# Cross-attention on eight cores: constants made on the chip, x in 4608-byte rows, output weights loaded late, and the last chunk's text and image keys in the two halves of the array

## The chip, the cores and the metric

The kernel runs on all 8 cores of one Trainium2 chip, one program per core, and each core computes two of the sixteen batch elements. Nothing is exchanged between cores. A core has a matrix engine (TensorE, PE in the profile, with its weight loads as PEld), three other compute engines (VectorE or DVE, ScalarE or ACT, GpSimd or POOL) and a queue engine (SyncE or SP) that issues transfers; ACT issues a few too. The metric is the time on the device of the slowest core, in microseconds (us).

## What is computed

Twenty heads of width 16 attend from 128 tokens of `x` (width 320) to 128 context tokens (width 512). The context is split into four groups of 77 (text), 4 (object), 4 (others) and 43 (image) tokens. Each group has its own key and value weights and its own softmax; the four results are added, projected, and added to bias and `x`.

```python
q = heads(x @ to_q_w)
def sdpa(q, k, v):
    return softmax(q @ k.T / 4) @ v
h_txt = sdpa(q, heads(c[:, 0:77] @ to_k_w), heads(c[:, 0:77] @ to_v_w))
h_obj = sdpa(q, heads(c[:, 77:81] @ to_k_object_w), heads(c[:, 77:81] @ to_v_object_w))
h_oth = sdpa(q, heads(c[:, 81:85] @ to_k_others_w), heads(c[:, 81:85] @ to_v_others_w))
h_ip = sdpa(q, heads(c[:, 85:128] @ to_k_ip_w), heads(c[:, 85:128] @ to_v_ip_w))
out = merge(h_txt + h_obj + h_oth + h_ip) @ to_out_w + to_out_b + x
```

## The kernel before

All is fp32, with every engine's instructions and all waits on semaphores written out by hand. A core holds all its data in SBUF; the order of instructions on each engine is the order in the source. An fp32 matmul stands in the trace as two instructions.

**Loads.** SP issues in this order: two thirds of `xq` (x transposed, with the query weights beside it, 2304-byte rows, L215 and L216), the context `cc` (L217), the large key weights `wk` for text and image in two parts each (L219, L220), the small groups' key weights `wks` (L222), the value weights `wv` and `wvs` (L224, L226), and the output weights `wo` in four transfers (L228, L230). Later, behind waits, come the copies of values between partitions (L232 to L236), two copies of `v_small` (L240), then `xn` and `bias` (L241, L242) and at last the results (L245). ACT issues the last third of `xq` (L574) and `const`, 60 columns of constants for 128 rows (L575).

**Projection stage.** TensorE starts with `N_WARM` = 38 matmuls on zeros (L439), then projects the queries (`project_queries`, L251) over the three parts of `xq` in the order 0, 2, 1, transposes the group table `g_pad` (`turn_groups`, L265) and the queries (`turn_queries`, L260). `ident`, `half_of`, `g_pad`, `sum_of` and `sel_v` are built by DVE and POOL from `const` (L671 to L679, L730 to L737).

**Keys.** The 320 key columns are ordered into three chunks of 128, 128 and 64. The weights are put into that order in `wkh` by copies: the upper two of four contraction steps by ACT (L556), the lower two by DVE (L665), and the last chunk by POOL (L742), which writes its 64 columns twice (the twin), so that chunk 2 comes out in both halves of the 128 partitions. `text_keys(c)` for three chunks is followed by `image_keys(c)` for three chunks (L291, L300), into the same PSUM columns. DVE then writes each chunk twice into `kx`, times `half_of` plus the group's indicator (`keys_out`, L612). The small groups follow: `small_part` with `wks` in four 32-column strips (L271), `small_keys` (L306), `small_keys_out` (L620).

**Values, scores, softmax, output.** `values_a`, `small_part` with `wvs` (L271), `values_b` (L318 and three of L323 side by side in four column strips per step) and `small_sums` (L330) alternate with the score matmuls (L335). Row maxima go back into the padded queries; transposed scores (L342) carry them, ACT exponentiates (L566), sums, inverses and the division follow. `scores_and_turned(1, 4)` is the first to read `kx` of chunk 2 from partitions 64 to 127. `output_of_last` (L430) is the first to need `wo`; POOL adds `xn` and `bias` into `xb` (L753), and DVE adds that to the output (`result`, L659).

The waits on which the order of the key stage rests:

```python
def wait_for_weights(g, k, c):
    if c == 2:
        pe.wait_ge(wk_last, 2 * (g + 1))
    else:
        pe.wait_ge((wk_upper, wk_lower)[k // 2], 2 * g + c + 1)
```

Of the kernel before, what the change touches and what calls it, by code (L numbers as in the profile page):

```python
# [32 lines left out]
N_WARM = 38  # L33
# [33 lines left out]
def build(nc, xq_d, xn_d, cc_d, wk_d, wks_d, wv_d, wvs_d, wo_d, bo_d, const_d, krow_d, out_d):  # L67
    ctx = ExitStack()
    with ctx:
        def sb(name, shape, dt=F32):  # L70
            return ctx.enter_context(nc.sbuf_tensor(name, shape, dt))

        def sem(name):
            return ctx.enter_context(nc.semaphore(name))

        xq = [sb(f"xq{k}", [XC[k], T2 + C]) for k in range(3)]
# [4 lines left out]
        wkh = [sb(f"wkh{g}", [128, KC, NC * 128]) for g in range(2)]  # L81
# [6 lines left out]
        const = sb("const", [128, N_CONST])  # L88
        id_block, id_in, sel_k, half, group_of, is_small = (const[:, CONST_AT[n]:CONST_AT[n + 1]] for n in range(6))
# [37 lines left out]
        x_in = [sem(f"x_in{k}") for k in range(3)]  # L127
# [5 lines left out]
        c_in, w_o, xn_in, bias_in, const_in = (sem(n) for n in ("c_in", "w_o", "xn_in", "bias_in", "const_in"))  # L133
# [9 lines left out]
        k_done, kx_out, ks_done, ks_out, k_small = (sem(n) for n in ("k_done", "kx_out", "ks_done", "ks_out", "k_small"))  # L143
# [69 lines left out]
        @block.sync  # L213
        def _(sp):
            sp.dma_start(xq[0][:, :], xq_d[0:128]).then_inc(x_in[0], 16)  # L215
            sp.dma_start(xq[1][:, :], xq_d[128:256]).then_inc(x_in[1], 16)  # L216
            sp.dma_start(cc[:, :], cc_d).then_inc(c_in, 16)  # L217
            for g in range(2):
                sp.dma_start(wk[g][:, 0:KC * 128], wk_d[g][:, 0:KC * 128]).then_inc(w_k_half[g], 16)  # L219
                sp.dma_start(wk[g][:, KC * 128:], wk_d[g][:, KC * 128:]).then_inc(w_k[g], 16)  # L220
            for g in range(2):
                sp.dma_start(wks[:, g, :, :], wks_d[g]).then_inc(w_ks[g], 16)  # L222
            for g in range(2):
                sp.dma_start(wv[g][:, :, :], wv_d[g]).then_inc(w_v[g], 16)  # L224
            for g in range(2):
                sp.dma_start(wvs[:, g, :, :], wvs_d[g]).then_inc(w_vs[g], 16)  # L226
            for c in range(2):
                sp.dma_start(wo[:, c, :], wo_d[0:256].rearrange("(i c d) n -> c i d n", c=2, d=HD)[c]).then_inc(w_o, 16)  # L228
            for b in range(B):
                sp.dma_start(wo[b * 64:b * 64 + XC[2], 2, :], wo_d[256:C]).then_inc(w_o, 16)  # L230
            sp.wait_ge(va_out, 2)
            sp.dma_start(v_all[0:N_A - N_TXT, 1, :], v_a[N_TXT:N_A, :]).then_inc(v_in[1], 16)  # L232
            sp.wait_ge(vb_out, 1)
            for b in range(B):
                sp.dma_start(v_all[N_TXT:N_BIG, b, :], v_b[TOK + b * N_IP:TOK + (b + 1) * N_IP, :]).then_inc(v_in[b], 16)
            sp.dma_start(v_all[N_A - N_TXT:N_TXT, 1, :], v_b[0:N_LEFT, :]).then_inc(v_in[1], 16)  # L236
            sp.wait_ge(cleared, 1)
            sp.wait_ge(small_out, 1)
            for b in range(B):
                sp.dma_start(v_pad[N_BIG:S, b, :, :], v_small[b * TOK:b * TOK + N_SML, :, :]).then_inc(v_small_in[b], 16)  # L240
            sp.dma_start(xn[:, :, :], xn_d).then_inc(xn_in, 16)  # L241
            sp.dma_start(bias[:, :], bo_d.partition_broadcast(128)).then_inc(bias_in, 16)  # L242
            for b in range(B):
                sp.wait_ge(res_done, b + 1)
                sp.dma_start(out_d[b], res[:, b, :]).then_inc(stored, 16)  # L245
            sp.wait_ge(stored, 16 * B)

        @block.tensor
        def _(pe):
            def project_queries(k, b):  # L250
                mm = nc.tensor.matmul(ps_o[:, b, 0:C], xq[k][:, b * S:(b + 1) * S], xq[k][:, T2:T2 + C],  # L251
                                      start=(k == 0), stop=(k == 1))
                if k == 1:
                    mm.then_inc(q_done[b], 1)
# [20 lines left out]
            def key_columns(c, first, n):  # L275
                return ps_k[:, c * T2:(c + 1) * T2].rearrange("p (b t) -> p b t", b=B)[:, :, first:first + n]

            def k_weights(g, k, c):
                return wkh[g][:, k, c * 128:(c + 1) * 128]

            def wait_for_weights(g, k, c):
                if c == 2:
                    pe.wait_ge(wk_last, 2 * (g + 1))
                else:
                    pe.wait_ge((wk_upper, wk_lower)[k // 2], 2 * g + c + 1)
# [186 lines left out]
            pe.wait_ge(kx_out, 2 * NC + 2)  # L472
# [17 lines left out]
            turn_maxima(1)  # L490
            scores_and_turned(1, 4)
# [46 lines left out]
        def _(act):  # L538
# [35 lines left out]
            act.dma_start(xq[2][:, :], xq_d[256:C]).then_inc(x_in[2], 16)  # L574
            act.dma_start(const[:, :], const_d).then_inc(const_in, 16)  # L575
# [9 lines left out]
            turned_out(2)  # L585
            act.wait_ge(va_done, 1)
# [21 lines left out]
        def _(dve):  # L608
            def keys_out(c):
                dve.wait_ge(k_done, max(c + 1, 2))  # L610
                for e in range(2):
                    nc.vector.scalar_tensor_tensor(kx[:, e, c, :, 0:N_BIG],  # L612
                                                   ps_k[:, c * T2:(c + 1) * T2].rearrange("p (b t) -> p b t", b=B)[:, :, 0:N_BIG],
                                                   half_of[:, e:e + 1], view(ind[e], (0, B), (1, N_BIG)),
                                                   ALU.mult, ALU.add).then_inc(kx_out, 1)

# [62 lines left out]
            nc.vector.tensor_reduce(half_of[:, :], view(id_block, (1, 2), (2, 4)), AX_X, ALU.add).then_inc(half_set, 1)  # L679
# [143 lines left out]
```

## Time and profile before

| | us |
|---|---|
| three runs | 53.32, 57.17, 57.56; median 57.17 |
| the profiled execution | 53.06 |
| its span, slowest of 8 cores (range) | 51.3 (50.5 to 51.3) |
| PE / PEld busy | 45.4 / 33.2 |
| DVE / ACT / POOL busy | 26.5 / 15.6 / 9.1 |
| read from HBM | 7.52 MB |

The span runs from the first to the last instruction of one core; the profiled execution's own time also holds what lies before and after it. Busy time of PE is modelled, as matmuls are pipelined, so a wait can stand inside it; starts of instructions are recorded. An idle time is put down to what ended it.

### The profile page before, as it was taken

To read this page: it belongs to the slowest core of one execution; us is meant where nothing else is said; L and a number is where in the kernel's file an instruction comes from. 1 tells how busy PE (TensorE), PEld (TensorE's weight loads), DVE (VectorE), ACT (ScalarE), POOL (GpSimd) and SP (SyncE) were. 2 spreads that over 40 slices of the span, in tenths; PEclk is the share of its full clock that TensorE was granted. 3 is DMA by queue.
4 is the path that set the end of the run, shared out by engine and by line. 5 is a ranking of instruction groups with operands and counts; after the bars stand their busy time and mean duration, and the time that the engine had idled before them with its cause. 6 is when DMAs were issued, how large, how long until landed. Compare 5 with 4: busy or idle time off the path is not lost.

```text
span 51.3 us, 1426 instructions; the slowest of 8 cores (50.5 to 51.3 us)
## 1 busy us (share of the span) xinstructions
PE 45.4 (89%) x618; PEld 33.2 (65%) x618; DVE 26.5 (52%) x56; ACT 15.6 (31%) x29; POOL 9.1 (18%) x22
## 2 busy tenths in 40 slices
PE   2999999979999999999979999789999869999800
PEld 2999635679999547677814348668878637758300
DVE  1940030296081991349589212914279896791520
ACT  0180000494800008000913034899680020223000
POOL 5900040029083000000000000003125900000000
PEclk9999999999999999999999999999999999999999
DMA  0399899998999999897522000236730000000042
GB/s 0 59 324 211 183 269 332 280 316 306 297 367 308 332 332 344 304 380 259 175 93 87 1 0 4 26 60 74 235 142 6 0 0 13 0 0 13 0 150 106
DMA packets 3323, 8.19 MB, mean 160 GB/s; under 512 B 514, under 2 KB 1445, under 8 KB 3317
## 3 DMA queue, kind: packets, MB, share of 16 engines
q1 hardware_dynamic: 3093, 7.92, 51.0%
q10 hardware_dynamic: 224, 0.18, 1.6%
q8 instruction: 5, 0.08, 0.6%
q14 instruction: 1, 0.01, 0.1%
HBM read 7.52 MB, written 0.33 MB: 153 GB/s over the span
## 4 chain that ended last, share of the span: by engine, by line
PE 38%; DMA 37%; SPq 13%; DVE 4%; issue 2%; ACT 1%
DMA wvs<-in_wvs 37%; PE ps_t L433 5%; PE ps_o L402 4%; PE ps_s L412 4%; PE ps_p L318 4%; SPq L224 2%; SPq L222 2%; SPq L220 2%; DVE q_pad L631 2%; PE ps_p L393 2%; PE ps_t L402 2%; PE ps_s L342 2%; PE ps_t L335 2%; PE ps_o L393 2%; PE ps_t L393 2%
## 5 line engine op out<-in xcount | busy, mean ns | idle before, releaser
L748 POOL COPY v_pad<-v_all 120x128 f32<-120x128 f32 (+1 forms) x6 | 1.4, 275 | 21.5 <-DMA v_all<-v_b 21.5
L439 PE MATMUL ps_s<-zeros 128*128 128x128 bf16 x38 | 4.2, 313 | 1.0 <-DVE zeros L667 1.0
L251 PE MATMUL ps_o<-xq 128*128 128x320 f32 (+1 forms) x12 | 4.8, 548 | 0.0
L439 PEld LDWEIGHTS ps_s<-zeros 128*128 128x128 bf16 x38 | 4.0, 149 | 1.0 <-DVE zeros L667 1.0
L742 POOL COPY wkh<-wk 128x256 f32<-128x256 f32 x4 | 3.3, 849 | 4.8 <-DMA wk<-in_wk 4.8
L251 PEld LDWEIGHTS ps_o<-xq 128*128 128x128 f32 (+1 forms) x12 | 2.6, 237 | 1.9 <-issue 1.5
L631 DVE TENSOR_REDUCE q_pad<-ps_s 128x8 f32<-128x616 f32 (+1 forms) x4 | 2.4, 654 | 2.1 <-PE ps_o L335 1.3
L291 PE MATMUL ps_t<-cc,wkh 128*128 128x154 f32 x24 | 3.4, 299 | 0.0
L665 DVE COPY wkh<-wk 128x256 f32<-128x256 f32 x4 | 2.3, 621 | 1.8 <-DMA wk<-in_wk 1.8
L291 PEld LDWEIGHTS ps_t<-cc,wkh 128*128 128x128 f32 x24 | 3.2, 190 | 0.1
L631 DVE TENSOR_REDUCE q_pad<-ps_t 128x8 f32<-128x616 f32 (+1 forms) x4 | 2.4, 652 | 1.0 <-PE ps_t L335 1.0
L612 DVE SCALAR_TENSOR_TENSOR kx<-ps_t,half_of,spread_of 128x240 f32<-128x240 f32 x6 | 2.3, 461 | 1.1 <-PE ps_t L300 1.1
L300 PE MATMUL ps_t<-cc,wkh 128*128 128x96 f32 x24 | 2.8, 274 | 0.0
L556 ACT ACTIVATE wkh<-wk 128x256 f32<-128x256 f32 x4 | 2.5, 664 | 1.0 <-DMA wk<-in_wk 1.0
L300 PEld LDWEIGHTS ps_t<-cc,wkh 128*128 128x128 f32 x24 | 2.8, 192 | 0.0
L433 PE MATMUL ps_t<-wo,oT 128*128 128x320 f32 x8 | 2.7, 458 | 0.0
L311 PE MATMUL ps_p<-wv,cc 128*128 128x320 f32 x8 | 2.7, 456 | 0.0
L572 ACT ACTIVATE oT<-ps_s 128x128 f32<-128x128 f32 x4 | 1.1, 278 | 4.6 <-PE ps_s L412 4.6
L566 ACT ACTIVATE pT<-ps_s 128x1024 f32<-128x1024 f32 x2 | 2.0, 1025 | 1.1 <-PE ps_p L342 0.6
L335 PEld LDWEIGHTS ps_s<-kx,qs 32*128 32x128 f32 x32 | 2.0, 186 | 0.6 <-issue 0.6
L402 PEld LDWEIGHTS ps_o<-rz,spread_of 32*128 32x128 f32 x32 | 2.0, 186 | 0.6 <-issue 0.4
L672 DVE TENSOR_TENSOR ident<-const 128x128 f32<-128x128 f32 x1 | 0.3, 293 | 3.9 <-DMA const<-in_const 3.9
(110 smaller groups left out, 96.2 us busy)
## 6 DMA issues: line engine op xcount, KB each, us to landing
wks<-in_wks SPq DMA_DIRECT2D x2, 640.0 KB, 11.9
wv<-in_wv SPq DMA_DIRECT2D x2, 640.0 KB, 14.6
wvs<-in_wvs SPq DMA_DIRECT2D x2, 640.0 KB, 17.7
wk<-in_wk SPq DMA_DIRECT2D x2, 384.0 KB, 9.6
xq<-in_xq SPq DMA_DIRECT2D x2, 288.0 KB, 4.4
cc<-in_cc SPq DMA_DIRECT2D x1, 512.0 KB, 7.6
wk<-in_wk SPq DMA_DIRECT2D x2, 256.0 KB, 8.8
wo<-in_wo SPq DMA_DIRECT2D x2, 160.0 KB
```

The costliest lines, as they stand in the source:

```text
L251: mm = nc.tensor.matmul(ps_o[:, b, 0:C], xq[k][:, b * S:(b + 1) * S], xq[k][:, T2:T2 + C], start=(k == 0), stop=(k == 1))
L291: nc.tensor.matmul(key_columns(c, 0, N_TXT), k_weights(0, k, c), cT[:, k, 0:B * N_TXT].rearrange("p (b t) -> p b t", b=B), start=(k == 0), ...
L300: mm = nc.tensor.matmul(key_columns(c, N_TXT, WIDE), k_weights(1, k, c), keys, start=(k == 0), stop=(k == KC - 1))
L311: mm = nc.tensor.matmul(ps_p[:, 1, 0:C], cT[:, k, 0:N_A], wv[0][:, k, :], start=(k == 0), stop=(k == KC - 1))
L335: return nc.tensor.matmul(scores_at(n)[:, j, i * S:(i + 1) * S], qs[c][strip_of(n, j), i, :], kx[strip_of(n, j), e, c, b, :], start=True, ...
L393: mm = nc.tensor.matmul(sums_at(c)[strip_of(n, j), 0:S], sum_of[:, i, :], pT[:, n, j, i, :], start=(i == 0), stop=(i == EB - 1))
L402: mm = nc.tensor.matmul(spread_at(n)[:, j, i * S:(i + 1) * S], spread_of[rows, i, :], rz[rows, c, :], start=True, stop=True)
L433: mm = nc.tensor.matmul(outputs_of(b), oT[:, c, b, :], wo[:, c, :], start=False, stop=(c == 0))
L439: nc.tensor.matmul(ps_s[:, 0, 0:128], zeros[:, :], zeros[:, :], start=True, stop=True)
L556: nc.scalar.activation(to, of, ACT.Copy).then_inc(wk_upper, 1)
L631: nc.vector.tensor_reduce(view(q_pad[:, first + g:], (STRIP, 2), (Q_B, EB), (1, 1)), src[:, :, k0:k1], AX_X, ALU.max, negate=True)
L742: nc.gpsimd.tensor_copy(to, of).then_inc(wk_last, 1)
```

## The change

Four things are changed together.

- `const` is no longer loaded. POOL makes `from_key` (steps at the group borders) and `ident` with memsets and `affine_select`; DVE derives the group table, `id_block`, `sel_k` and `half_of` from them with a subtraction and reductions.
- `xq` parts 0 and 1 are one transfer of 128 rows of 4608 bytes (partition p gets input rows 2p and 2p + 1). The projection takes ACT's part first, then the pair. `N_WARM` is 44.
- The four `wo` transfers are issued after the `v_small` copies, ahead of `xn` and `bias`.
- The last chunk's keys: `text_keys` and `image_keys` run for two chunks, and `last_keys` puts the text keys (64 columns, PSUM partitions 0 to 63) and the image keys (partitions 64 to 127) side by side. POOL copies the last chunk's weights once instead of twice. DVE evicts it with four instructions, the image keys from partitions 64 to 127 into 0 to 63; ACT copies the result into partitions 64 to 127 (the twin).

```diff
-N_WARM = 38
+N_WARM = 44
...
+        xq_pair = sb("xq_pair", [128, 2, T2 + C])
+        xq_rest = sb("xq_rest", [XC[2], T2 + C])
+        xq = [xq_pair[:, 0, :], xq_pair[:, 1, :], xq_rest[:, :]]
...
-            sp.dma_start(xq[0][:, :], xq_d[0:128]).then_inc(x_in[0], 16)
-            sp.dma_start(xq[1][:, :], xq_d[128:256]).then_inc(x_in[1], 16)
+            sp.dma_start(xq_pair[:, :, :], xq_d[0:256].rearrange("(p k) n -> p k n", k=2)).then_inc(x_in[0], 16)
...
-            for c in range(2):
-                sp.dma_start(wo[:, c, :], wo_d[0:256].rearrange("(i c d) n -> c i d n", c=2, d=HD)[c]).then_inc(w_o, 16)
-            for b in range(B):
-                sp.dma_start(wo[b * 64:b * 64 + XC[2], 2, :], wo_d[256:C]).then_inc(w_o, 16)
             sp.wait_ge(va_out, 2)
...
                 sp.dma_start(v_pad[N_BIG:S, b, :, :], v_small[b * TOK:b * TOK + N_SML, :, :]).then_inc(v_small_in[b], 16)
+            for c in range(2):
+                sp.dma_start(wo[:, c, :], wo_d[0:256].rearrange("(i c d) n -> c i d n", c=2, d=HD)[c]).then_inc(w_o, 16)
+            for b in range(B):
+                sp.dma_start(wo[b * 64:b * 64 + XC[2], 2, :], wo_d[256:C]).then_inc(w_o, 16)
             sp.dma_start(xn[:, :, :], xn_d).then_inc(xn_in, 16)
...
+            def last_keys():
+
+                pe.wait_ge(wk_last, 2)
+                text = ps_k[0:XC[2], 2 * T2:3 * T2].rearrange("p (b t) -> p b t", b=B)[:, :, 0:N_TXT]
+                image = ps_k[64:64 + XC[2], 2 * T2:3 * T2].rearrange("p (b t) -> p b t", b=B)[:, :, N_TXT:N_BIG]
+                for k in range(KC):
+                    nc.tensor.matmul(text, wkh[0][:, k, 256:C], cT[:, k, 0:B * N_TXT].rearrange("p (b t) -> p b t", b=B),
+                                     start=(k == 0), stop=(k == KC - 1))
+                    mm = nc.tensor.matmul(image, wkh[1][:, k, 256:C],
+                                          cT[:, k, B * N_TXT:C_W].rearrange("p (b t) -> p b t", b=B),
+                                          start=(k == 0), stop=(k == KC - 1))
+                mm.then_inc(k_done, 1)
...
-            for k in (0, 2, 1):
-                pe.wait_ge(x_in[k], 16)
+            for k in (2, 0, 1):
+                pe.wait_ge(x_in[k // 2], 16)
...
-            for c in range(NC):
+            for c in range(2):
                 text_keys(c)
-            for c in range(NC):
+            for c in range(2):
                 image_keys(c)
+            last_keys()
...
+            pe.wait_ge(twin_out, 1)
             scores_and_turned(1, 4)
...
-            act.dma_start(xq[2][:, :], xq_d[256:C]).then_inc(x_in[2], 16)
-            act.dma_start(const[:, :], const_d).then_inc(const_in, 16)
+            act.dma_start(xq_rest[:, :], xq_d[256:C]).then_inc(x_in[1], 16)
...
             turned_out(2)
+            act.wait_ge(kx_out, 8)
+            for e in range(2):
+                copied = nc.scalar.activation(kx[64:128, e, 2, :, 0:N_BIG], kx[0:64, e, 2, :, 0:N_BIG], ACT.Copy)
+            copied.then_inc(twin_out, 1)
...
+            def last_keys_out():
+
+                dve.wait_ge(k_done, 3)
+                for e in range(2):
+                    for rows, first, n in ((slice(0, 64), 0, N_TXT), (slice(64, 128), N_TXT, N_IP)):
+                        nc.vector.scalar_tensor_tensor(kx[0:XC[2], e, 2, :, first:first + n],
+                                                       ps_k[rows, 2 * T2:3 * T2].rearrange("p (b t) -> p b t", b=B)[:, :, first:first + n],
+                                                       half_of[rows, e:e + 1], view(ind[e][rows, first:], (0, B), (1, n)),
+                                                       ALU.mult, ALU.add).then_inc(kx_out, 1)
...
-            dve.wait_ge(const_in, 16)
-            nc.vector.tensor_tensor(ident[:, :].rearrange("p (a b) -> p a b", b=ID),
...
+            dve.wait_ge(from_key_set, 3)
+            nc.vector.tensor_tensor(group_of, from_key[:, 0:G], from_key[:, 1:G + 1], ALU.subtract).then_inc(group_set, 1)
...
+            dve.wait_ge(ident_set, 1)
+            nc.vector.tensor_reduce(id_block[:, :], ident[:, :].rearrange("p (a b) -> p a b", b=ID), AX_X,
+                                    ALU.add).then_inc(block_set, 1)
+            nc.vector.tensor_reduce(sel_k, view(ident[:, 0:], (1, B * N_SML), (TOK, KC)), AX_X, ALU.add).then_inc(block_set, 1)
+            dve.wait_ge(block_set, 2)
+            nc.vector.tensor_reduce(half_of[:, :], view(id_block[:, 0:], (1, 2), (2, 4)), AX_X, ALU.add).then_inc(half_set, 1)
...
+            nc.gpsimd.memset(from_key[:, :], 1.0).then_inc(key_ones, 1)
+            nc.gpsimd.memset(ident[:, :], 1.0).then_inc(ones_set, 1)
+            pool.wait_ge(key_ones, 1)
+            nc.gpsimd.affine_select(out=from_key[:, 1:2], in_=from_key[:, 1:2], pattern=[[0, 1]], compare_op=ALU.is_ge,
+                                    fill=0.0, base=-N_TXT, channel_multiplier=1).then_inc(from_key_set, 1)
+            nc.gpsimd.affine_select(out=from_key[:, 2:4], in_=from_key[:, 2:4], pattern=[[-N_OBJ, 2]],
+                                    compare_op=ALU.is_ge, fill=0.0, base=-N_BIG, channel_multiplier=1).then_inc(from_key_set, 1)
+            nc.gpsimd.memset(from_key[:, G:G + 1], 0.0).then_inc(from_key_set, 1)
+            pool.wait_ge(ones_set, 1)
+            nc.gpsimd.affine_select(out=ident[:, :], in_=ident[:, :], pattern=[[-1, 128]], compare_op=ALU.is_equal,
+                                    fill=0.0, base=0, channel_multiplier=1).then_inc(ident_set, 1)
             nc.gpsimd.memset(sum_of[:, :, :], 0.0).then_inc(sum_cleared, 1)
...
-                for twin in range(2):
-                    to, of = in_heads(wkh[g], wk[g], 2, twin)
-                    nc.gpsimd.tensor_copy(to, of).then_inc(wk_last, 1)
+                to, of = in_heads(wkh[g], wk[g], 2)
+                nc.gpsimd.tensor_copy(to, of).then_inc(wk_last, 1)
```

## Rows read from the trace of the kernel before

**Rows 1.** Spans and granted clock of the cores.
```profile
core 3: 51.3 us, clock 1.000
...
core 5: 51.3 us, clock 1.000
```

**Rows 2.** Chain that ended last, core 3: start us, us, what.
```profile
7.99 18.81 DMA wvs<-in_wvs
...
48.52 0.49 DVE res L659
```

**Rows 3.** Stretches, core 3: us, busy of PE, PEld, DVE, ACT, POOL, clock, DMA, GB/s.
```profile
4.00:6.50 2.50, 2.50 (x15) 2.11 (x13) 0.00 (x0) 0.00 (x0) 0.00 (x0) 1.00 0.95 204
6.50:10.00 3.50, 3.50 (x13) 1.82 (x13) 0.60 (x4) 0.56 (x3) 0.61 (x3) 1.00 0.95 290
```

**Rows 4.** Timeline of PE, core 3: start us, us, operation, [idle before <-releaser].
```profile
0.99 4.23 PE L439 MATMUL ps_s<-zeros 128*128 128x128 bf16 x38 [0.99 <-DVE zeros L667]
...
11.12 3.43 PE L291 MATMUL ps_t<-cc,wkh 128*128 128x154 f32 x24
14.39 2.81 PE L300 MATMUL ps_t<-cc,wkh 128*128 128x96 f32 x24
17.14 0.74 PE L271 MATMUL ps_p<-wks,cS 128*32 128x320 f32 x8
17.81 0.66 PE L260 MATMUL ps_s<-ident,q_pad 128*128 128x128 f32 x4
```

**Rows 5.** Timeline of PE, core 5, projection to keys.
```profile
4.70 3.89 PE L251 MATMUL ps_o<-xq 128*128 128x320 f32 x12
...
10.74 0.76 PE L291 MATMUL ps_t<-cc,wkh 128*128 128x154 f32 x4 [0.72 <-ACT wkh L556]
12.14 2.88 PE L291 MATMUL ps_t<-cc,wkh 128*128 128x154 f32 x20 [0.64 <-DVE wkh L665]
...
17.61 0.75 PE L271 MATMUL ps_p<-wks,cS 128*32 128x320 f32 x8
```

**Rows 6.** Timeline of DVE, second group's key weights: core 3, then core 5.
```profile
14.23 1.15 DVE L665 COPY wkh<-wk 128x256 f32<-128x256 f32 x2 [1.84 <-DMA wk<-in_wk]
...
14.30 1.16 DVE L665 COPY wkh<-wk 128x256 f32<-128x256 f32 x2 [1.44 <-DMA wk<-in_wk]
```

**Rows 7.** Timeline of PE, core 3, from the last value weight on.
```profile
26.84 0.74 PE L271 MATMUL ps_p<-wvs,cS 128*32 128x320 f32 x8 [0.35 <-DMA wvs<-in_wvs]
27.40 0.43 PE L318 MATMUL ps_p<-wv,cc 128*26 128x320 f32 x1
...
27.67 0.43 PE L318 MATMUL ps_p<-wv,cc 128*26 128x320 f32 x1
```

**Rows 8.** DMA issues, core 3: operation xcount, KB each, median us to landing.
```profile
xn<-in_xn SPq DMA_DIRECT2D x1, 320.0 KB, 4.9
...
xq<-in_xq ACTq DMA_DIRECT2D x1, 144.0 KB, 4.5
...
const<-in_const ACTq DMA_DIRECT2D x1, 30.0 KB, 5.7
```

**Rows 9.** Timeline of SP's queue, core 3: start us, us of issue.
```profile
10.24 5.23 SPq L230 DMA_DIRECT2D wo<-in_wo  x2
...
33.90 0.56 SPq L241 DMA_DIRECT2D xn<-in_xn  x1
```

**Rows 10.** Timeline of DVE, ACT, POOL and PE, core 3.
```profile
16.46 2.34 DVE L612 SCALAR_TENSOR_TENSOR kx<-ps_t,half_of,spread_of 128x240 f32<-128x240 f32 x6 [1.08 <-PE ps_t L300]
...
20.70 0.44 DVE L620 SCALAR_TENSOR_TENSOR kx<-ps_o,half_of,spread_of 128x48 f32<-128x48 f32 x2 [1.30 <-PE ps_o L306]
...
24.31 0.43 ACT L587 ACTIVATE v_a<-ps_p 64x320 f32<-64x320 f32 x1 [3.98 <-PE ps_p L311]
...
39.33 1.69 POOL L753 TENSOR_TENSOR xb<-xn,bias 128x320 f32<-128x320 f32 x2 [0.54 <-DMA bias<-in_bo]
...
41.94 0.81 PE L430 MATMUL ps_t<-wo,oT 64*128 64x320 f32 x4 [0.50 <-ACT oT L602]
```

More of the change, by code:

```diff
@@ L74, in sem @@
             return ctx.enter_context(nc.semaphore(name))
-        xq = [sb(f"xq{k}", [XC[k], T2 + C]) for k in range(3)]
+        xq_pair = sb("xq_pair", [128, 2, T2 + C])
+        xq_rest = sb("xq_rest", [XC[2], T2 + C])
+        xq = [xq_pair[:, 0, :], xq_pair[:, 1, :], xq_rest[:, :]]
         cc = sb("cc", [128, KC * (C_W + B * N_SML)])
@@ L80, in build @@
         wk = [sb(f"wk{g}", [128, KC * C]) for g in range(2)]
-        wkh = [sb(f"wkh{g}", [128, KC, NC * 128]) for g in range(2)]
+        wkh = [sb(f"wkh{g}", [128, KC, C]) for g in range(2)]
         wv = [sb(f"wv{g}", [128, KC, C]) for g in range(2)]
@@ L87, in build @@
         bias = sb("bias", [128, C])
-        const = sb("const", [128, N_CONST])
-        id_block, id_in, sel_k, half, group_of, is_small = (const[:, CONST_AT[n]:CONST_AT[n + 1]] for n in range(6))
+        from_key = sb("from_key", [128, G + 1])
+        group_tile = sb("group_of", [128, G])
+        group_of = group_tile[:, :]
+        id_block = sb("id_block", [128, 128 // ID])
+        sel_tile = sb("sel_k", [128, B * N_SML])
+        sel_k = sel_tile[:, :]
         ident = sb("ident", [128, 128])
@@ L125, in build @@
         q_at = (ps_s[:, 0, :], ps_s[:, 1, :], ps_p[0:XC[2], 0, :])
-        x_in = [sem(f"x_in{k}") for k in range(3)]
+        x_in = [sem(f"x_in{k}") for k in range(2)]
         w_k = [sem(f"w_k{g}") for g in range(2)]
@@ L132, in build @@
         w_vs = [sem(f"w_vs{g}") for g in range(2)]
-        c_in, w_o, xn_in, bias_in, const_in = (sem(n) for n in ("c_in", "w_o", "xn_in", "bias_in", "const_in"))
+        c_in, w_o, xn_in, bias_in = (sem(n) for n in ("c_in", "w_o", "xn_in", "bias_in"))
+        ones_set, key_ones, from_key_set, group_set, block_set = (
+            sem(n) for n in ("ones_set", "key_ones", "from_key_set", "group_set", "block_set"))
         warm, q_cleared, c_cleared, g_cleared, c_small = (
@@ L142, in build @@
         wk_upper, wk_lower, wk_last = sem("wk_upper"), sem("wk_lower"), sem("wk_last")
-        k_done, kx_out, ks_done, ks_out, k_small = (sem(n) for n in ("k_done", "kx_out", "ks_done", "ks_out", "k_small"))
+        k_done, kx_out, twin_out, ks_done, ks_out, k_small = (
+            sem(n) for n in ("k_done", "kx_out", "twin_out", "ks_done", "ks_out", "k_small"))
         va_done, va_out, vb_done, vb_out = (sem(n) for n in ("va_done", "va_out", "vb_done", "vb_out"))
@@ L167, in in_heads @@
                 n = KC // 2
-                return (view(to[:, part * n, c * 128:], (NC * 128, n), (HD, HP), (1, HD)),
+                return (view(to[:, part * n, c * 128:], (C, n), (HD, HP), (1, HD)),
                         view(w[:, part * n * 256 + c * 128:], (256, n), (1, HP), (HP, HD)))
-            return (view(to[:, 0, 256 + part * XC[2]:], (NC * 128, KC), (HD, HP // 2), (1, HD)),
+            return (view(to[:, 0, 256:], (C, KC), (HD, HP // 2), (1, HD)),
                     view(w[:, KC * 256:], (XC[2], KC), (1, HP // 2), (HP // 2, HD)))
@@ L251, in project_queries @@
                 mm = nc.tensor.matmul(ps_o[:, b, 0:C], xq[k][:, b * S:(b + 1) * S], xq[k][:, T2:T2 + C],
-                                      start=(k == 0), stop=(k == 1))
+                                      start=(k == 2), stop=(k == 1))
                 if k == 1:
@@ L281, in wait_for_weights @@
             def wait_for_weights(g, k, c):
[L282 to L285, printed above, removed]
+                pe.wait_ge((wk_upper, wk_lower)[k // 2], 2 * g + c + 1)
             def text_keys(c):
@@ L471, in _ @@
                 pe.wait_ge(qs_out[c], 1)
-            pe.wait_ge(kx_out, 2 * NC + 2)
+            pe.wait_ge(kx_out, 10)
             scores_of_both(4, 0)
@@ L670, in _ @@
             nc.vector.memset(cS[:, :, :, :], 0.0).then_inc(c_cleared, 1)
-            dve.wait_ge(const_in, 16)
-            nc.vector.tensor_tensor(ident[:, :].rearrange("p (a b) -> p a b", b=ID),
-                                    id_block.rearrange("p (a o) -> p a o", o=1).to_broadcast([128, 128 // ID, ID]),
-                                    id_in.rearrange("p (o b) -> p o b", o=1).to_broadcast([128, 128 // ID, ID]),
-                                    ALU.mult).then_inc(ident_set, 1)
+            dve.wait_ge(from_key_set, 3)
+            nc.vector.tensor_tensor(group_of, from_key[:, 0:G], from_key[:, 1:G + 1], ALU.subtract).then_inc(group_set, 1)
+            dve.wait_ge(group_set, 1)
             dve.wait_ge(g_cleared, 1)
@@ L678, in _ @@
                                   view(group_of, (0, EB), (0, 4), (1, G))).then_inc(g_set, 1)
-            nc.vector.tensor_reduce(half_of[:, :], view(id_block, (1, 2), (2, 4)), AX_X, ALU.add).then_inc(half_set, 1)
+            dve.wait_ge(ident_set, 1)
[4 more added lines that the diff above has]
+            nc.vector.tensor_reduce(half_of[:, :], view(id_block[:, 0:], (1, 2), (2, 4)), AX_X, ALU.add).then_inc(half_set, 1)
             dve.wait_ge(q_done[1], 1)
@@ L699, in _ @@
             dve.wait_ge(half_set, 1)
-            for c in range(NC):
+            for c in range(2):
                 keys_out(c)
+            last_keys_out()
             dve.wait_ge(turned, 3)
@@ L729, in _ @@
             nc.gpsimd.memset(v_small[:, :, :].rearrange("p e n -> p (e n)"), 0.0).then_inc(cleared, 1)
-            pool.wait_ge(const_in, 16)
+            pool.wait_ge(group_set, 1)
             pool.wait_ge(sum_cleared, 1)
@@ L735, in _ @@
             pool.wait_ge(sel_cleared, 1)
+            pool.wait_ge(block_set, 2)
             nc.gpsimd.tensor_copy(view(sel_v[:, 0:], (TOK, B), (1, N_SML)),
```

## The prediction

> **What bounds the kernel now.** I read the spans first. Cores 3 and 5 stand at 51.3 us, the longest of the eight [rows 1], and they differ in what holds them, so the forecast must hold for both. The profiled execution took 53.06 us, 1.76 more than that span; I keep this remainder. The three runs shown took 53.32, 57.17 and 57.56: the median lies 4.11 us above the profiled execution, the lowest run 0.26. The sum below is made at the profiled level. Nothing in the change touches what lies between these levels, so a median like the one shown would read the sum plus about 4.1.
>
> The chain of waits comes next. Its longest link on core 3 is the last value weight, `wvs`: issued at 7.99, landed 18.81 us later [rows 2]. The stretches show the stream before it: 204 GB/s from 4 to 6.5 us and 290 from 6.5 to 10, with the DMA share at 0.95 in both [rows 3]. The weak stretch is the one in which `x` and `const` arrive.
>
> The timeline of TensorE then says who sets which stage. On core 3 the text keys run from 11.12 to 14.39 and the image keys to 17.14 without a wait [rows 4]; the next wait is 0.35 us for `wvs`, ended at 26.84 [rows 7]. On core 5 the text keys wait 0.72 us for a key weight copied by ACT and 0.64 for one copied by DVE [rows 5]. Both copies wait for `wk`: DVE's copy of the second group starts at 14.23 on core 3 and 14.30 on core 5, released by the transfer [rows 6]. So up to 27 us TensorE and the stream run nearly level. What speeds one of them alone is worth the lead that the other leaves it, no more.
>
> **The change, part by part.**
>
> *Last chunk of keys.* A text instruction costs 3.27/24 = 0.136 us (11.12 to 14.39), an image one 2.75/24 = 0.115 [rows 4]. Gone are the third text chunk, 8 x 0.136 = 1.09, and the third image chunk, 8 x 0.115 = 0.92. New are 8 text and 8 image instructions of 64 columns each, side by side. The trace has no such pair. Its nearest row is L318, which runs in one column strip beside three of L323: the next L318 starts 0.27 us later [rows 7], where four such 320-column streams in turn, at the text price by length, would take 4 x 0.28. So the pair should cost the longer stream alone, 1.09 in all; if the halves don't overlap, 1.09 + 0.92 as before. I take the overlap: 0.92 saved.
>
> A change of strip width may cost something. The eight L271 instructions are two rounds of the 0.27 just read, 0.54; the next group starts 0.67 after them [rows 4, 7]; 0.13 is left over. The new group adds one such change of width, so I charge 0.1 and keep 0.82. The Trainium skill, TensorEngine Tiling (Array Packing), Key Properties, says that changing the tiling mode, not just the tile, drains the engine. By it the 0.13 is a drain and is due once more; without it 0.92 stay.
>
> What this is worth is read where the second group's weights arrive. DVE copies them as a pair of 1.15; the first is ready 0.58 in, at 14.81 on core 3 and 14.88 on core 5 [rows 6]. Only then can the lower half of image chunk 0 run. Behind that point stood 0.46 + 0.92 + 0.92 = 2.30 us; now stand 0.46 + 0.92 + 1.09 + 0.1 = 2.57. TensorE reaches the point earlier, as a text chunk is gone from ahead of it, but waits there. With the transfers as before, core 5 ends its keys at 14.88 + 2.57 = 17.45, where the next group started at 17.61 [rows 5]: 0.16 gained. Core 3 ends at 17.38 against 17.14: 0.24 lost, which its wait of 0.35 for `wvs` swallows. By itself the cut pays nothing on the slowest cores. With the weights early enough it would pay 0.82. I take 0.0.
>
> *The stream.* Gone from ahead of the weights is `const`: 30 KB that took 5.7 us to land, where 144 KB of `x` on the same queue took 4.5 [rows 8]. The two large `x` transfers become one, with rows twice as long. At the least this frees 30 KB, at 290 GB/s 0.11 us. At the most the weak stretch goes: 2.5 us at 204 GB/s are 510 KB, which at 290 take 1.76, so 0.74 [rows 3]. I take the middle, 0.4, for every landing after it. `wo`, 480 KB, leaves the place behind `wvs` in the same queue. That is worth nothing if queues keep order, and at most the 0.35 that core 3 waited for `wvs`; I take 0.1, near the lower bound.
>
> *Warm-up and query order.* Thirty-eight dummies took 4.23 us [rows 4], 0.11 each, so six more are up to 0.67; on core 5, where the projection began at 4.70, (4.70 - 0.99)/38 = 0.098, 0.59. The projection now starts with ACT's transfer, which lands near 0.74 + 4.5 = 5.24, and takes 3.89 [rows 5, 8]: it ends at 9.1 to 9.2 instead of 8.59, at most 0.6 later, under the 0.72 that TensorE waited at 10.74. On core 3, 0.67 later puts the text keys at 11.79; two chunks and an upper half, 2.18 + 0.46, end at 14.43, where the DVE copy comes at 14.81, or 14.41 with the stream 0.4 earlier. The cover just suffices. Without it the price is 0.6.
>
> *Constants made on POOL and DVE.* POOL's selections aren't in the trace. The lower bound is nothing; the upper is the 0.85 of a 128x320 addition [rows 10]. Six instructions from 0.74 on are done by 5.8; three DVE reductions at up to 0.58 [rows 6] by 7.6, ahead of the first use at 8.59 on core 5. POOL's clears move behind them, and what they clear is used after 20 us. Hidden; past 8.6 each us would cost one.
>
> *Eviction and twin.* Four DVE evictions stand for two. A pair took 2 x 0.39 = 0.78 (2.34/6); the four take between 4 x 0.22, the 48-element row, and 4 x 0.39, so 0.1 to 0.8 more, inside the 1.30 that DVE idled before L620 [rows 10]. ACT's two copies of 64x240, at most as long as its 0.43 for 320 columns, fall into the 3.98 it idles before L587 [rows 10], and TensorE asks for them only after `small_sums`. POOL copies one tile less per group. All hidden.
>
> *`wo` late, `xn` and `bias` behind it.* SP issues `wo` after `v_small`, at 33.90, where `xn` stood. An issue costs between 0.56 (`xn`) and 2.6 (L230's two in 5.23, the queue full) [rows 9]; the queue is short there, so I take 0.6. The last of four is issued at 35.7 and, with `xn`'s 4.9 to landing [rows 8], is there at 40.6. L430 wants it at 41.94 [rows 10], now about 41.4. `xn` starts at 36.3 instead of 33.90, so POOL's addition moves from 39.33 to 41.7 and ends at 43.4, ahead of the last of DVE's results at 48.52 [rows 2, 10]. Hidden by 0.8 and some 4 us.
>
> *Sum.* 53.06 - 0.4 (stream) - 0.1 (`wo` gone from the tail) - 0.0 (keys) = 52.56, say **52.6 us**. Its own range is 52.0 to 53.2.
>
> **The rivals.**
>
> *A, only bytes.* The absence of `const` saves its bytes and no more: 53.06 - 0.11 = 52.95, or 53.0. For it: the DMA share is 0.95 in the weak stretch too. Against: its 204 GB/s. The Trainium skill, DMA: Bandwidth & Descriptors, Issuing engines are not separate DMA queues, says that DMAs of all issuers run and interleave on the same 16 engines; by that rule `const` gives back only its own engine time, and A holds.
>
> *B, both yield.* The weak stretch goes (0.74), the tail gains 0.2 and the weights come early enough for 0.2 of the keys' cut: 53.06 - 1.14 = 51.9. For it: TensorE waits 0.72 and 0.64 for `wk` on core 5. Against: core 3 doesn't.
>
> *C, slower: `wo` late.* If the four issues go as slowly as L230's, the last starts at 33.90 + 3 x 2.6 = 41.7 and lands at 46.6, 5.2 after 41.4: 52.6 + 5.2 = 57.8. It costs from a landing at 41.4 on and makes the kernel slower by over 2% from 43.0, that is from 1.4 us an issue. For it: these are the same four transfers. Against: `xn` took 0.56 at that place.
>
> **How the numbers follow.** Chances: forecast 0.55, A 0.20, B 0.15, C 0.10. A measurement of this kernel can tell about 2%, 1.06 us, from no change. Faster by that needs 52.0 or less: B, and 0.05 from the lower edge of the forecast, 0.20. Slower is C, 0.10. Within 2% remains 0.70. The range starts at 51.8, just under B. A median read as the 57.17 was would stand at 52.6 + 4.1 = 56.7, or 57.1 with A, so the range ends at 57.2, which takes in C from 43.0 to a landing near 46.
>
> **What would show it.** Right: DVE's second key copy starts near 13.8 rather than 14.2 and TensorE waits for it; the keys end 0.3 to 0.6 earlier on core 5; `wvs` lands near 26.3; L430 waits for no transfer. The pair is right at 1.1 us for its 16 instructions; 1.9 says that the halves don't overlap. Wrong: text keys later than 11.8, constants used at 9 us or later, still 204 GB/s from 4 to 6.5 us, or L430 released by `wo`.

## The result, and the profile after

The kernel after took 55.70 us in the median of four executions (55.51 to 56.20), the kernel before 55.28 on the same chip (four, 53.32 to 57.56). Of both kernels some executions are disturbed on single cores, and the ratios here leave those out: after to before 1.048, 95% interval 1.024 to 1.071. The change made the kernel slower by about 2.5 us. Forecast was 52.6, 0.5 less than before. That 55.70 lies inside the range is luck: the range reached up to 57.2 for a median read as high as the 57.17 was and for `wo` landing late, and neither is what happened.

In what follows the dummies are the `N_WARM` matmuls on zeros, the pair is the one transfer of 576 KB that SP issues, and ACT's part is the last chunk of `x`, 144 KB. The profiled execution took 55.62 us, 1.72 more than its longest span, so the loss is in the spans; of before, the longest were 51.3 [rows 1]. The view of the cores, after:

```profile
core 0: 49.8 us, clock 1.000
core 1: 50.7 us, clock 0.998
core 2: 53.9 us, clock 0.937
core 3: 52.7 us, clock 0.968
core 4: 50.6 us, clock 0.997
core 5: 52.5 us, clock 0.967
core 6: 52.0 us, clock 0.967
core 7: 49.5 us, clock 1.000
```

The cores fall apart. Cores 0 and 7 are 1.5 us or more below the 51.3 of before; cores 2, 3, 5 and 6 are above it, at a lower clock. The slowest core sets the time. The timeline of TensorE on core 2 (start us, us, operation, idle before and what ended it):

```profile
1.06 3.97 PE L457 MATMUL ps_s<-zeros 128*128 128x128 bf16 x44 [1.06 <-DVE zeros L700]
7.27 2.48 PE L259 MATMUL ps_o<-xq_rest 64*128 64x320 f32 x4 [2.24 <-DMA xq_rest<-in_xq]
9.68 4.62 PE L259 MATMUL ps_o<-xq_pair 128*128 128x320 f32 x8
```

and on core 0, the same lines up to the small keys (L279):

```profile
1.06 4.88 PE L457 MATMUL ps_s<-zeros 128*128 128x128 bf16 x44 [1.06 <-DVE zeros L700]
5.97 1.44 PE L259 MATMUL ps_o<-xq_rest 64*128 64x320 f32 x4
7.34 2.42 PE L259 MATMUL ps_o<-xq_pair 128*128 128x320 f32 x8
9.60 0.60 PE L273 MATMUL ps_p<-ident,g_pad 128*128 128x128 f32 x4
...
15.10 0.34 PE L315 MATMUL ps_t<-cc,wkh 128*64 128x154 f32 x1
...
16.29 0.74 PE L279 MATMUL ps_p<-wks,cS 128*32 128x320 f32 x8
```

Core 2 waits 2.24 us for the part of `x` that ACT issued and then runs the twelve projection instructions in 6.83 us (7.27 to 14.10, where L273 follows), core 0 in 3.63 (5.97 to 9.60). The later start is 1.30, the slow stretch 3.20, together 4.50; 4.1 of it stand at the end (53.9 against 49.8). The stretches of core 2 (us, busy of PE, PEld, DVE, ACT, POOL, granted clock, DMA, GB/s) give the clock:

```profile
5.00:6.00 1.00, 0.03 (x1) 0.00 (x0) 0.00 (x0) 0.00 (x0) 0.00 (x0) 1.00 0.92 166
6.00:7.00 1.00, 0.00 (x0) 0.00 (x0) 0.00 (x0) 0.00 (x0) 0.00 (x0) 1.00 0.86 256
7.00:8.00 1.00, 0.73 (x2) 0.54 (x3) 0.00 (x0) 0.00 (x0) 0.00 (x0) 0.66 0.93 309
8.00:14.00 6.00, 6.00 (x12) 3.36 (x11) 0.00 (x0) 0.72 (x4) 0.88 (x2) 0.50 1.02 312
14.00:15.00 1.00, 0.73 (x5) 0.39 (x3) 0.67 (x4) 0.95 (x2) 0.40 (x1) 0.93 1.01 323
```

TensorE did next to nothing from 5.03 to 7.27. From 8 to 14 it was granted 0.50, the 1.2 GHz level, and then rose to 2.4 GHz again. What it waited for stands in the DMA issues of core 2 (operation xcount, KB, us to landing); ACT's part, 4.5 before [rows 8], lands after the pair:

```profile
xq_pair<-in_xq SPq DMA_DIRECT2D x1, 576.0 KB, 5.9
xq_rest<-in_xq ACTq DMA_DIRECT2D x1, 144.0 KB, 6.4
```

### The profile page after: what moved, and what is told of

It reads as the page before. It is cut to its first block, busy times and chain, and to the rows that moved or that the text cites. A ratio compares the mean times of both kernels' runs of the same rounds, so it can differ in the third digit from the quotient of the medians.

```text
span 53.9 us, 1449 instructions; the slowest of 8 cores (49.5 to 53.9 us)
## 1 busy us (share of the span) xinstructions
PE 46.3 (86%) x624; PEld 33.4 (62%) x624; DVE 26.2 (49%) x60; ACT 16.2 (30%) x31; POOL 7.7 (14%) x26
## 4 chain that ended last, share of the span: by engine, by line
PE 75%; DMA 12%; DVE 5%; ACT 2%; issue 1%
PE ps_o L259 13%; DMA xq_rest<-in_xq 12%; PE ps_t L451 5%; PE ps_p L279 5%; PE ps_p L329 5%; PE ps_t L296 4%; PE ps_s L353 4%; PE ps_o L420 4%; PE ps_s L430 4%; PE ps_p L336 4%; PE ps_t L305 3%; DVE q_pad L664 2%; PE ps_s L268 2%; PE ps_t L353 2%; PE ps_t L420 2%; PE ps_s L360 2%
## 5 line engine op out<-in xcount | busy, mean ns | idle before, releaser
L719 DVE COPY q_pad<-ps_o 128x128 f32<-128x128 f32 x2 | 0.5, 286 | 10.3 <-PE ps_o L259 10.3
L259 PE MATMUL ps_o<-xq_pair 128*128 128x320 f32 x8 | 4.6, 759 | 0.0
L259 PE MATMUL ps_o<-xq_rest 64*128 64x320 f32 x4 | 2.5, 772 | 2.2 <-DMA xq_rest<-in_xq 2.2
L259 PEld LDWEIGHTS ps_o<-xq_pair 128*128 128x128 f32 x8 | 2.5, 330 | 2.0 <-issue 2.0
L635 DVE SCALAR_TENSOR_TENSOR kx<-ps_t,half_of,spread_of 128x240 f32<-128x240 f32 x4 | 1.6, 462 | 2.9 <-PE ps_t L305 2.9
L259 PEld LDWEIGHTS ps_o<-xq_rest 64*128 64x128 f32 x4 | 1.1, 317 | 2.8 <-DMA xq_rest<-in_xq 2.4
L790 POOL COPY wkh<-wk 128x256 f32<-128x256 f32 x2 | 1.3, 642 | 9.0 <-DMA wk<-in_wk 9.0
L296 PE MATMUL ps_t<-cc,wkh 128*128 128x154 f32 x16 | 2.4, 300 | 0.0
L420 PE MATMUL ps_o<-rz,spread_of 32*128 32x128 f32 x32 | 2.3, 283 | 0.0
```

The lines of the kernel that those rows point to most:

```text
L296: nc.tensor.matmul(key_columns(c, 0, N_TXT), k_weights(0, k, c), cT[:, k, 0:B * N_TXT].rearrange("p (b t) -> p b t", b=B), start=(k == 0), ...
L420: mm = nc.tensor.matmul(spread_at(n)[:, j, i * S:(i + 1) * S], spread_of[rows, i, :], rz[rows, c, :], start=True, stop=True)
```

## The experiments

Three theories. **T1**: ACT's part of `x` lands behind the whole pair; TensorE idles between dummies and projection and then works at the lower clock; without this the change gains 1 to 1.5 us. **T2**: the clock falls from something else, more dummies or the load of eight cores. **T3**: the loss sits in the constants, `wo` or the keys. On why the part is late there are two more, **Q** and **S**, below. The table gives the median, the ratio to the executions of before that were taken beside it (with its interval), the core readings with a clock under 0.98 in all executions, and the median span of a core.

| kernel | us | ratio | low clock | span |
|---|---|---|---|---|
| before (the 21 executions beside g1 to g4) | 54.20 | 1 | 13 of 168 | 50.80 |
| after | 55.70 | 1.048 [1.024, 1.071] | 16 of 32 | 51.25 |
| e1, after, 72 dummies | 53.48 | 1.006 [0.998, 1.014] | 0 of 80 | 51.05 |
| e2, after, `x` as before | 52.38 | 0.979 [0.954, 1.003] | 1 of 32 | 49.80 |
| e3, before, `x` as after | 56.51 | 1.061 [1.041, 1.080] | 12 of 32 | 51.85 |
| e4, before, waits for all of `x` | 56.84 | 1.060 [1.023, 1.096] | 4 of 32 | 51.60 |
| f1, after, pair in two halves | 52.75 | 0.979 [0.960, 0.998] | 2 of 32 | 49.90 |
| f2, after, pair in short rows | 56.25 | 1.053 [1.033, 1.073] | 28 of 48 | 52.70 |
| f3, after, last chunk first on SP | 53.36 | too few | 3 of 32 | 50.25 |
| e9, after, pair first | 53.14 | 0.981 [0.962, 1.000] | 1 of 32 | 50.15 |
| g1, before, keys alone | 54.52 | 0.990 [0.982, 0.997] | 6 of 56 | 50.65 |
| g2, before, constants alone | 53.54 | 0.993 [0.986, 1.001] | 3 of 96 | 50.60 |
| g3, before, `wo` late alone | 53.07 | 0.998 [0.991, 1.005] | 0 of 80 | 50.60 |
| g4, f1 with 50 dummies | 52.30 | 0.976 [0.969, 0.983] | 1 of 48 | 50.10 |

**Is it the idle time?**

```diff
-N_WARM = 44
+N_WARM = 72
```

> The changed kernel with 72 dummy matmuls in place of 44, so that TensorE works on until ACT's part of x has landed. Theory 1 (that part lands behind the whole pair, TensorE idles about 2 us between dummies and projection, and its clock then falls to half): no idle of over 0.5 us ahead of the projection, no core under a mean clock of 0.99, slowest core 50.5 to 51.3, time 52.3 to 53.2. Theory 2 (more dummies or the load of eight cores lower the clock, not the idle time): as many cores or more at a mean clock under 0.97, time 55.5 or more.

With more dummies the loss is gone, and 0 of 80 readings are low. The time, 53.48, is a little above the 52.3 to 53.2 expected, and cores 5 and 6 still waited 0.78 and 0.36 us, at full clock. Core 2, timeline of TensorE:

```profile
1.06 6.83 PE L457 MATMUL ps_s<-zeros 128*128 128x128 bf16 x72 [1.06 <-DVE zeros L700]
7.82 1.34 PE L259 MATMUL ps_o<-xq_rest 64*128 64x320 f32 x4
9.09 2.42 PE L259 MATMUL ps_o<-xq_pair 128*128 128x320 f32 x8
```

The projection starts 0.55 us later than on core 2 of after and is done 2.8 earlier (at 11.35; 14.10 there). Nor does the kernel gain: the dummies only fill the wait.

The kernel before, with the wait and nothing else:

```diff
-            for k in (0, 2, 1):
+            for k in range(3):
                 pe.wait_ge(x_in[k], 16)
+            for k in (0, 2, 1):
                 for b in range(B):
```

> The kernel before, only that TensorE waits for all three parts of x ahead of its first projection, so that it idles from the end of the 38 dummies (4.6 to 5.0 us) to about 6.2. Theory 1: an idle time of 1.2 to 1.6 us is added and nothing else; on some of the cores the clock falls, which costs them 1.5 to 4 us, so 54 to 56. Theory 2: the clock stays up, the delay of 0.5 to 1.3 us is mostly hidden behind the key weights, 53.3 to 54.0.

The wait alone gives a loss as large as that of after, and more than the 54 to 56 expected. Core 4, then core 7:

```profile
0.99 4.23 PE L439 MATMUL ps_s<-zeros 128*128 128x128 bf16 x38 [0.99 <-DVE zeros L668]
5.97 7.33 PE L251 MATMUL ps_o<-xq 128*128 128x320 f32 x12 [0.74 <-DMA xq<-in_xq]
...
0.99 4.24 PE L439 MATMUL ps_s<-zeros 128*128 128x128 bf16 x38 [0.99 <-DVE zeros L668]
5.96 3.86 PE L251 MATMUL ps_o<-xq 128*128 128x320 f32 x12 [0.73 <-DMA xq<-in_xq]
```

Waits of 0.74 and 0.73 us, yet 7.33 against 3.86 for the same twelve instructions. On core 4 the whole projection took the time of the lower level although the clock column reads 1.00 there: its first record of the clock comes at 13.4 us, after the projection. Ahead of a core's first record the durations have to be read, and the column of low readings counts too few: of the four slow cores in this execution (0, 4, 5 and 6) it shows one. The profiles of all fourteen kernels, 112 core timelines, show that the slow stretch comes with a wait, and not that a wait always brings it. Of 67 cores without a wait inside or ahead of the projection none took more than 4.67 us from its first instruction to the next group. Of 45 with a wait 21 took 5.15 to 7.13: their waits went from 0.27 to 2.61 us, those of the other 24 from 0.23 to 1.64. All 13 cores that waited longer than 1.64 us were slow, and 8 of the 32 that waited less or as long. On 15 of the 21 the trace records the clock at 2.4 GHz first and at 1.2 in the projection. On the other six (three of e4, one each of e3, f2 and e9) the first record comes at 10.5 us or later; the dummies took 0.111 us each there, so the clock had not risen when the projection began.

**Which part carries it?** e2 takes the `x` part out of after (loads, order, 38 dummies); e3 puts it alone into before. In outline, e3:

```diff
-N_WARM = 38
+N_WARM = 44
...
-            sp.dma_start(xq[0][:, :], xq_d[0:128]).then_inc(x_in[0], 16)
-            sp.dma_start(xq[1][:, :], xq_d[128:256]).then_inc(x_in[1], 16)
+            sp.dma_start(xq_pair[:, :, :], xq_d[0:256].rearrange("(p k) n -> p k n", k=2)).then_inc(x_in[0], 16)
...
-            for k in (0, 2, 1):
-                pe.wait_ge(x_in[k], 16)
+            for k in (2, 0, 1):
+                pe.wait_ge(x_in[k // 2], 16)
```

> The changed kernel with x, the order of the projection and the 38 dummies as before; constants made on the chip, wo late and the side by side keys stay. Theory 1: the loss goes entirely, no core under 0.99, time 52.2 to 52.9. Theory 3 (the loss sits in the constants, in wo or in the keys): still over 54.5.

> The kernel before with the change to x alone: the pair in 4608-byte rows, ACT's part taken first, 44 dummies; const is still loaded. Theory 1: one to five cores at a mean clock of 0.94 to 0.97, time 55 to 56.5, as in the whole change. Theory 3: 53.0 to 53.8.

e3 loses 6% by itself; e2 stands 2% under before, though its interval just includes 1. The one low reading of e2, where none was expected, is core 4, at 0.50 from 22 to 24 us after a wait of 0.86 for the first values' weights that ended at 20.66: another wait, later. T3 falls. T2 falls with e1 and e4: after's 44 dummies don't do it, and with before's 38 a wait does.

**Why does ACT's part land late?** Q: its packets stand behind the whole transfer that SP issued first. S: longer rows take a larger share of each turn. f1 keeps the rows and cuts the transfer; f2 keeps one transfer and cuts the rows.

```diff
f1:
-            sp.dma_start(xq_pair[:, :, :], xq_d[0:256].rearrange("(p k) n -> p k n", k=2)).then_inc(x_in[0], 16)
+            for h in range(2):
+                sp.dma_start(xq_pair[h * 64:h * 64 + 64, :, :],
+                             xq_d[h * 128:h * 128 + 128].rearrange("(p k) n -> p k n", k=2)).then_inc(x_in[0], 16)
...
-                pe.wait_ge(x_in[k // 2], 16)
+                pe.wait_ge(x_in[k // 2], 16 if k == 2 else 32)
f2, in place of the same line:
+            sp.dma_start(xq_pair[:, :, :], xq_d[0:256].rearrange("(k p) n -> p k n", k=2)).then_inc(x_in[0], 16)
```

> The kernel after, with the pair of x chunks in two transfers of 64 partitions, each in 4608-byte rows, in place of one. Q (ACT's 144 KB stand behind the whole transfer that SP issued first): ACT's part now lands between the halves, 4.5 to 5.2 us after its issue where it took 5.1 to 6.8, the wait ahead of the projection is under 0.5 us, the clock stays at 1.0 on at least six cores, 52.0 to 53.0 us. S (a 4608-byte row takes twice the turn of a 2304-byte row, so ACT's part gets a third of the stream): the rows are as long as before, ACT's part takes 5.1 to 6.8 us again, 55 to 56.5 us.

> The kernel after, with the pair in one transfer but in 2304-byte rows (256 of them). Q: one transfer still stands ahead of ACT's part, which takes 5.1 to 6.8 us, TensorE waits about 2 us, two to five cores lose the clock, 55 to 56.5 us. S: the turns are equal, ACT's part lands 4.4 to 5 us after its issue, 52.0 to 53.0 us.

DMA issues, f1 on core 2 (SP's two halves, ACT's part):

```profile
xq_pair<-in_xq SPq DMA_DIRECT2D x2, 288.0 KB, 4.8
xq_rest<-in_xq ACTq DMA_DIRECT2D x1, 144.0 KB, 4.7
```

and f2 on core 3:

```profile
xq_pair<-in_xq SPq DMA_DIRECT2D x1, 576.0 KB, 6.3
xq_rest<-in_xq ACTq DMA_DIRECT2D x1, 144.0 KB, 6.6
```

Q holds, S falls. On the eight cores of f1 the part takes 4.7 to 5.2 us, as long as the middle of SP's two halves or up to 0.4 less, and f1 is 2% faster than before; on all eight of f2 it lands 0.3 to 1.2 us after the one transfer, and the loss stays, though the rows are short. What each queue had started by 3.9 us shows it directly (packets, MB, share; q1 is SP's queue, q10 holds ACT's one transfer), on core 2 of after and then of f1:

```profile
q1 hardware_dynamic: 96, 0.44, 45.8%
...
q1 hardware_dynamic: 81, 0.31, 32.8%
q10 hardware_dynamic: 42, 0.09, 10.8%
```

In after nothing of ACT's part had started by then. The Trainium skill, DMA: Bandwidth & Descriptors, Queues, rings and completion order, says that an engine takes turns between queues and drains a whole packet of one before it switches. These runs agree if a transfer's share on an engine goes as one turn. Such a turn would hold several of the profile's packets, since 0.44 MB in 96 packets are 4608 bytes each, one row; this last step is argued, not shown.

f3 issues the last chunk on SP ahead of the pair; e9 projects the pair first and the last chunk last (its first and last marks for the sum in PSUM move along, not shown).

```diff
f3, on SP ahead of the pair, gone from ACT:
+            sp.dma_start(xq_rest[:, :], xq_d[256:C]).then_inc(x_in[1], 16)
e9:
-            for k in (2, 0, 1):
+            for k in (0, 1, 2):
```

> The kernel after, with the last chunk's transfer issued by SP ahead of the pair, in one queue. T1 (the loss is the wait ahead of the projection, whatever order the queues take): the part lands first, in under 5 us, no wait between dummies and projection, all clocks at 1.0, 51.8 to 52.8 us. T2b (4608-byte rows or the order 2, 0, 1 of the projection cost by themselves): 55 us or more.

> The kernel after, projecting the pair first and ACT's part last, so that the wait ahead of the projection is for the pair (4.5 to 5.9 us from its issue). T1: the wait is 0 to 0.8 us in place of 0 to 2.2, fewer cores lose the clock (none to two of eight), 52.3 to 54.5 us. If the order of landing doesn't matter: 55 to 56.5 us.

Both remove most of the loss and neither all of the wait. In f3 the last chunk lands 2.6 to 3.0 us after its issue on all cores, but then core 4 waits for the pair inside the projection; its twelve instructions end 6.55 us after they began:

```profile
5.18 1.34 PE L260 MATMUL ps_o<-xq_rest 64*128 64x320 f32 x4
7.82 4.08 PE L260 MATMUL ps_o<-xq_pair 128*128 128x320 f32 x8 [1.30 <-DMA xq_pair<-in_xq]
```

f3 missed its 51.8 to 52.8: the order moved the wait instead of removing it. In e9 five cores wait 0.83 to 1.63 us for the pair, where at most 0.8 was expected, and one of them, core 1, runs slowly after it.

**What are the other parts worth?** g1, g2 and g3 each add one part to before, as the diff of the change has it: the last chunk's keys with eviction and twin; the constants, without their transfer; the four `wo` transfers behind `v_small`.

> The kernel before with the last chunk's keys in two halves (weights in C columns, one POOL copy a group, the twin by ACT) and nothing else. The prediction's term: 0.0 on the slowest cores, since the pair waits for the second group's weights; median span of the cores 50.8 to 51.1 us as before (50.9 in the runs so far). K (the keys carry the gain that the changes other than x's showed, 1.1 us in the median span): 49.9 to 50.2 us, ratio 0.98.

> The kernel before with its constants made on the chip and no constants' transfer, nothing else. The prediction's term: 0.4 us less (0.11 to 0.74), median span of the cores 50.3 to 50.8 us. C (the constants carry the 1.1 us): 49.8 to 50.1 us. K: no change, 50.8 to 51 us.

> The kernel before with the output weights' transfers moved behind the values' copies on SP, nothing else. The prediction's term: 0.1 us less, 50.7 to 50.9 us. W (the 1.1 us come from here, as the stream to the last weights gets shorter): 49.8 to 50.1 us. Rival C of the prediction, wo late: 55 us or more.

Taken on the 53.1 us of before in these executions: keys 0.55 us less (0.16 to 0.95), constants 0.35 (0.73 less to 0.03 more), `wo` 0.10 (0.46 less to 0.27 more). The three ratios add up to 1.9%; e2 and f1 show 2.1%. None of K, C and W, which gave one part the whole 1.1 us, holds. The keys are the least settled: g1's median span, 50.65, is only 0.15 under the 50.80 of before, between the 50.8 of no effect and K's 50.2.

**A version that beats both.** f1 with `N_WARM = 50`:

> The kernel after with the pair in two transfers of 64 partitions, as in the run with two halves, and 50 dummies in place of 44 (0.6 us more at full clock). T1: the waits ahead of and in the projection (up to 0.57 us) and the wait for the first values' weights at 20.8 us (0.3 to 0.8) shrink, no core loses the clock, the runs agree more closely, 52.0 to 52.8 us. If later work simply adds: 52.8 to 53.4 us.

It is 2.4% faster than before. Core 3, the one core of eight with a wait in or ahead of the projection:

```profile
1.06 5.51 PE L459 MATMUL ps_s<-zeros 128*128 128x128 bf16 x50 [1.06 <-DVE zeros L702]
6.50 1.34 PE L261 MATMUL ps_o<-xq_rest 64*128 64x320 f32 x4
8.09 2.42 PE L261 MATMUL ps_o<-xq_pair 128*128 128x320 f32 x8 [0.25 <-DMA xq_pair<-in_xq]
```

There the six dummies more took 0.64 us (4.87 in f1), 0.11 each, which is the price at the lower clock and not, as expected, at the full one. In f1 four cores waited 0.16 to 0.77 us for the first values' weights at 20.2 to 20.9, and core 4, with the 0.77, was granted 0.57 of the clock from 22 to 26; in g4 none of the eight waits there. Whether the six dummies or the chance of one execution did that can't be said: the intervals of f1 and g4 overlap.

## Why the prediction was wrong, by its own steps

**The step that failed** is "Warm-up and query order": "The projection now starts with ACT's transfer, which lands near 0.74 + 4.5 = 5.24", and its price "at most 0.6 later ... Without it the price is 0.6". Both halves missed. The 4.5 us were read in a queue order that the change itself undid: before, ACT's 144 KB landed between two SP transfers of 288 KB; now one transfer of 576 KB stands ahead. On core 2 it landed at 0.81 + 6.41 = 7.22:

```profile
0.81 6.41 DMA xq_rest<-in_xq
7.27 7.04 PE ps_o L259 x12
```

This is the start of the chain of waits after, where `wvs` stood before [rows 2]. And the price of a wait there is not its length: 3.20 of core 2's 4.50 us are the slow projection. Idle time was charged at one for one, behind a warm-up that is there to have the clock high. The Trainium skill, TensorE: Matmul & The Clock Gate, HAM oscillation, tells of a kernel whose waits for DMAs send the array back to the low clock. Here 0.50 after 2.24 us of waiting agrees, but the waits of that kernel are longer, and in these traces a fall followed waits down to 1.30 us; the measurement decides. The text named its own sign, "text keys later than 11.8" (15.56 on core 2), but no rival held it; C, the only slower one, was another mechanism.

**The stream**: 0.4 forecast for `const` and the longer rows together; 0.35 measured by g2 for the constants alone, with an interval that reaches zero. In the eight core timelines the median end of the keys went from 17.40 to 16.97 us in g2, that of the first product with `wvs` from 26.0 to 25.6.

**The last chunk of keys**: the size was right, the worth was not. The pair takes 16.29 - 15.10 = 1.19 us on core 0, forecast 1.09 + 0.1, so the halves overlap; what of this the change of width took isn't separated. It was then put at 0.0 on the slowest cores; g1's ratio shows 0.55 (0.16 to 0.95), its median span 0.15. The sum over fixed landings was made for cores 3 and 5 of one execution, while the slowest core changes from one to the next. In g1 the median end of the keys is 17.16, 0.24 earlier than the 17.40 of before, but g3, which leaves the keys as they were, has 17.19, so this difference proves nothing. In e2, with all three parts, it is 16.28, 1.1 earlier.

**Constants, eviction, twin**: hidden, as said. Core 0, POOL, DVE, ACT:

```profile
1.39 0.30 POOL L773 TENSOR_SCALAR_AFFINE_SELECT ident<-ident 128x128 f32<-128x128 f32 x1
...
3.88 0.16 DVE L715 TENSOR_REDUCE half_of<-id_block 128x2 f32<-128x8 f32 x1
...
16.83 1.45 DVE L645 SCALAR_TENSOR_TENSOR kx<-ps_t,half_of,spread_of 64x154 f32<-64x154 f32 x4
...
19.85 0.44 DVE L653 SCALAR_TENSOR_TENSOR kx<-ps_o,half_of,spread_of 128x48 f32<-128x48 f32 x2 [0.85 <-PE ps_o L324]
...
19.51 0.69 ACT L607 ACTIVATE kx<-kx 64x240 f32<-64x240 f32 x2
```

The identity is done at 1.69 us and the last reduction at 4.04, where 5.8 and 7.6 had been allowed; the four evictions take 1.45, 0.67 more than a pair of 0.78, and DVE still idles 0.85 after them.

**`wo` late**: hidden, as said. SP's last issue ends at 34.21 + 1.16 = 35.4 (35.7 forecast for its start), and the first product with `wo` waits for ACT, as before [rows 10]; core 0:

```profile
34.21 1.16 SPq L248 DMA_DIRECT2D wo<-in_wo  x2
...
40.47 0.81 PE L448 MATMUL ps_t<-wo,oT 64*128 64x320 f32 x4 [0.49 <-ACT oT L625]
```

The margin is thinner than the 0.8 said: TensorE's weight loads on cores 0, 1, 3 and 6 show `wo` as the last to come, ahead of this line. It cost nothing in after: on all eight cores the line starts 0.14 or 0.15 us after ACT's copy ends, as before. In g4 `wo` does release this line on core 5, the sign that the prediction had named as wrong, with the same 0.14.

So the parts other than `x` gave more than the 0.5 forecast, about 1.1 us (e2, 0.979 of 53.1, though e2's interval takes in 0.5 too), and the `x` part took 3.2 by e3 (1.061 of 53.1) or 3.7 by after against e2.

## What to carry to other kernels

When a change merges two transfers, price again every transfer of another queue that used to land between them; its old landing time is not a property of its bytes. A gap between the warm-up and the first real work is priced at the work that would run at the low clock, not at its own length. And where eight cores run, an event that strikes some cores in some executions sets the time as soon as one core is struck: count cores over executions, don't average.

## What the runs showed of the hardware that was not expected

- A transfer of 144 KB on ACT's queue lands after a 576 KB transfer issued on SP's at the same time (6.4 against 5.9 us), in rows of 4608 bytes and of 2304 alike (f2), but among the halves when the same bytes go as two transfers (4.7 against their 4.8).
- Waits of nearly the same length (0.73 and 0.74 us, also 1.64 on one core of e4 and 1.64 on one of f2) left TensorE at either level. What decides between them is not settled by these runs; above 1.64 us every core was slow.
- The dummies themselves show the level: 4.88/44 = 0.111 us each on core 0 of after, 3.97/44 = 0.090 on core 2, where 13 of them stand between 4.0 and 4.5 us against 8 on core 0. So core 2's clock rose among its dummies, and it fell as the projection began. Core 0's rise came after its dummies, without a gap, and its projection ran in 3.63 us.
- The kernel before has cores at the low clock too, 13 of 168 readings; with `wo` moved late there were 0 of 80. Why is open.
